# A graph-network kernel on one core: 21 gathered blocks instead of 23, two sorts moved into the second convolution, a table stored in parts, and a bias added by VectorE

### Which function is being tuned?

```python
i = edge_index[0]; j = edge_index[1]
edge_feat = jnp.concatenate([x[i], x[j] - x[i]], axis=-1)
h = jax.nn.relu(edge_feat @ W1 + b1)
messages = jax.nn.relu(h @ W2 + b2)
out = jax.ops.segment_sum(messages, j, num_segments=N_NODES)
return out / jnp.maximum(deg, 1.0)[:, None]
```

### Which lines change?

- **Which blocks are gathered.** Blocks 2, 4 and 6 of every seven: 21 gathered, 28 sorted; 301 groups and 2156 tiles. The indices of the gathers are computed in three pieces (`fetch_rows`), and ACT lays the targets of the gathered blocks in three.
- **Two sorts in `CONV2`.** Those of blocks 0 and 1 are interleaved with the matmuls of blocks 13 to 23; the other 26 stay in the 26 quads. Their small tiles lie in `pairs_d`.
- **The table by parts.** `table3_d` is stored in seven parts, five of them between the piece loads of `BY_SRC`. POOL waits for all seven.
- **The bias.** `b2_rows` holds the bias in all 128 partitions; DVE adds it while it moves the sums from PSUM to SBUF (`add_bias`), `high` and `rests` read SBUF, and the matmul L2603 and `bias_parts` are gone. The loops run one group further behind: `add_messages(n-4)`.

```diff
-GATHERED = range(3, BLOCKS, 2)
+GATHERED = [b for b in range(BLOCKS) if b % PER_BANK in (2, 4, 6)]
+EARLY_SORTS = 2
+TABLE_PARTS = 5
...
+            def store_sources(k):
+                of = slice(k * PER_BANK, (k + 1) * PER_BANK)
+                sp.wait_ge(dense_out, CHUNKS * (LAYERS - 1) + 2 * (k + 1))
+                sp.dma_start(table3_d.rearrange("(b p) f -> p b f", p=P)[:, of, :], x3(5)[:, of, :])\
+                    .then_inc(table3_stored, 16)
+
             sp.wait_ge(w_used, 2 * QUADS * PIECES)
             for i in range(QUADS * PIECES):
                 g, j = divmod(i, PIECES)
+                if j == 0 and g - 4 in PART_OF and PART_OF[g - 4] < TABLE_PARTS:
+                    store_sources(PART_OF[g - 4])
...
-            sp.wait_ge(dense_out, CHUNKS * LAYERS)
-            sp.dma_start(table3_d.rearrange("(b p) f -> p b f", p=P), x3(5)).then_inc(table3_stored, 16)
+            for k in range(TABLE_PARTS, NBANK):
+                store_sources(k)
...
-            pool.wait_ge(table3_stored, 16)
+            pool.wait_ge(table3_stored, 16 * NBANK)
...
+                    if p == CONV2:
+                        if b in (13, 20):
+                            act.wait_ge(recs_laid, 1)
+                            pair_records(b // 20)
+                        if b == 23:
+                            lay_grid(1)
+                        if b == 19:
+                            lay_grid(0)
+                        if b in (15, 19):
+                            keep_base(b // 19)
+                        if b == 22:
+                            keep_slots(1)
...
+                    if p == CONV2 and b in (14, 18):
+                        dve.wait_ge(recs_laid, 1)
+                        mark(b // 18)
+                    if p == CONV2 and b in (16, 20):
+                        rank_slots(b // 20)
...
+                        if p == CONV2 and s == 45 and b in (15, 19):
+                            sum_base(b // 19)
+                        if p == CONV2 and s == 10 and b in (18, 22):
+                            place(b // 22)
+                        if p == CONV2 and s == 10 and b in (19, 23):
+                            turn_grid(b // 23)
...
+            def add_bias(m):
+                nt = group_tiles(m)
+                dve.wait_ge(msg_sums, m + 1)
+                if m >= 3:
+                    dve.wait_ge(msg_ready, m - 2)
+                v.tensor_tensor(rest_e[:, m % 3, 0:nt * D].rearrange("p (t f) -> p t f", t=nt),
+                                bank(2 + m % 2)[:, 0:nt * D].rearrange("p (t f) -> p t f", t=nt),
+                                b2_rows[:, None, :].to_broadcast([P, nt, D]), ALU.add).then_inc(msg_biased, 1)
...
-            for n in range(EGROUPS + 7):
+            for n in range(EGROUPS + 8):
                 if 0 <= n - 1 < EGROUPS:
-                    rests(n - 1)
+                    add_bias(n - 1)
+                if 0 <= n - 2 < EGROUPS:
+                    rests(n - 2)
                 if n + 2 < EGROUPS:
                     mark_rows(n + 2)
-                if 0 <= n - 2 < EGROUPS:
-                    lowest_parts(n - 2)
+                if 0 <= n - 3 < EGROUPS:
+                    lowest_parts(n - 3)
...
                 if m >= 2:
-                    pe.wait_ge(msg_rest, m - 1)
-                mm(bank(2 + m % 2)[:, 0:nt * D], ones_b[0:3, :], b2_parts[0:3, 0:nt * D], start=True, stop=False,
-                   skip_group_check=True)
+                    pe.wait_ge(msg_biased, m - 1)
...
-                if 0 <= n - 3 < EGROUPS:
-                    add_messages(n - 3)
+                if 0 <= n - 4 < EGROUPS:
+                    add_messages(n - 4)
```

More of the change, by code:

```diff
@@ L319, in build, with low_home, base_s, rec_pairs @@
             .rearrange("p (k f n) -> p k f n", k=TPB, f=2)
-        assert SORT_AT + 4 * MARKS_B + R_B + V_B <= RECS_AT and REC_FIELDS_AT + 24 * P <= RECS_AT
+        assert SORT_AT + 4 * MARKS_B + R_B + V_B <= RECS_AT and REC_FIELDS_AT + 12 * P <= SORT_AT
         tail = tab[:, 1, BLOCKS * D + 2 * QUAD * P:].bitcast(BF16)
-        base_s = tail[:, 0:4 * BUCKETS].rearrange("p (a n two) -> p a n two", a=2, two=2)
-        rec_pairs = tail[:, 200:200 + 12 * TPB].rearrange("p (a k t two) -> p a k t two", a=2, k=3, two=2)
-        grid_b = tail[:, 632:632 + 4 * BUCKETS].rearrange("p (a n) -> p a n", a=2)
-        grid_t = tail[:, 832:832 + 2 * P].rearrange("p (a n) -> p a n", a=2)
+        beside = pairs_d[:, :, :, :].rearrange("p a b f -> p (a b f)").bitcast(BF16)
+        homes = (beside, tail)
+        base_of = [t[:, 0:4 * BUCKETS].rearrange("p (a n two) -> p a n two", a=2, two=2) for t in homes]
+        pairs_of = [t[:, 200:200 + 12 * TPB].rearrange("p (a k t two) -> p a k t two", a=2, k=3, two=2) for t in homes]
+        grid_of = [t[:, 632:632 + 4 * BUCKETS].rearrange("p (a n) -> p a n", a=2) for t in homes]
+        turned_of = [t[:, 832:832 + 2 * P].rearrange("p (a n) -> p a n", a=2) for t in homes]
+        low_early = beside[:, 1088:1088 + 2 * EARLY_SORTS * BUCKETS].rearrange("p (a n two) -> p a n two", n=BUCKETS, two=2)
+        def low_home(i):
+            return low_early[:, i] if i < EARLY_SORTS else slot_low[:, SORTED[i], :, :]
+        def base_s(i):
+            return base_of[i >= EARLY_SORTS][:, i % 2]
+        def rec_pairs(i):
+            return pairs_of[i >= EARLY_SORTS][:, i % 2]
+        def grid_b(i):
+            return grid_of[i >= EARLY_SORTS][:, i % 2]
+        def grid_t(i):
+            return turned_of[i >= EARLY_SORTS][:, i % 2]
         pieces = halfwords(0, PIECE_SLOTS * PIECE * QUAD * P).rearrange("p (a n) -> p a n", a=PIECE_SLOTS)
@@ L1663, in quad_blocks, with gathered_of @@
             return min(QUAD, BLOCKS - g * QUAD)
-        def gathered_of(k):
-            first, last = GATHERED[0] * TPB, (GATHERED[-1] + 1) * TPB
-            return recs[:, k, first:last + TPB].rearrange("p (b k) -> p b k", k=2 * TPB)[:, :, 0:TPB]
+        def gathered_of(k, j):
+            return recs[:, k, 0:BLOCKS * TPB].rearrange("p (i b t) -> p i b t", b=PER_BANK, t=TPB)[:, :, 2 + 2 * j, :]
         def group_tiles(m):
@@ L1739, in store_grid @@
                     with nc.allow_non_contiguous_dma(reason="slot rows of one target block"):
-                        sp.dma_start(grid_d[SORTED[i], :, f, :], grid_t[f * BUCKETS:(f + 1) * BUCKETS, i % 2, :])\
+                        sp.dma_start(grid_d[SORTED[i], :, f, :], grid_t(i)[f * BUCKETS:(f + 1) * BUCKETS, :])\
                             .then_inc(grid_stored[i % 2], 16)
+            for i in range(EARLY_SORTS):
+                store_grid(i)
             for n in range(2 * QUADS):
@@ L1904, in scalar_dense @@
             act.wait_ge(recs_laid, RCH)
-            pair_records(0)
+            act.wait_ge(slots_kept, EARLY_SORTS)
+            for i in range(EARLY_SORTS):
+                nc.scalar.copy(slot_low[:, SORTED[i], :, :], low_home(i))
+            pair_records(EARLY_SORTS)
             for p in (MEAN1, MEAN2):
@@ L1952, in middle @@
                 nc.scalar.copy(msg_e[:, m % MSG_SETS, 0:nt, 1, :],
-                               rest_e[:, m % 2, 0:nt * D].rearrange("p (t f) -> p t f", t=nt)).then_inc(msg_mid, 1)
-            for n in range(EGROUPS + 6):
+                               rest_e[:, m % 3, 0:nt * D].rearrange("p (t f) -> p t f", t=nt)).then_inc(msg_mid, 1)
+            for n in range(EGROUPS + 7):
                 if n < EGROUPS:
@@ L1959, in scalar_dense @@
                     high(n - 1)
-                if 0 <= n - 2 < EGROUPS:
-                    middle(n - 2)
-                k = part_over(n - 5)
+                if 0 <= n - 3 < EGROUPS:
+                    middle(n - 3)
+                k = part_over(n - 6)
                 if k is not None:
@@ L2179, in rank_slots @@
                 dve.wait_ge(marked, i + 1)
-                node(v.tensor_tensor(along(run), along(run), each(base_s[:, i % 2], TPB), ALU.add))
+                node(v.tensor_tensor(along(run), along(run), each(base_s(i), TPB), ALU.add))
                 node(v.tensor_tensor(run, run, h, ALU.mult))
@@ L2189, in rank_slots @@
                 of = [along(fields[:, :, f, :]) for f in range(2)]
-                pair = [each(rec_pairs[:, i % 2, k], BUCKETS) for k in range(3)]
+                pair = [each(rec_pairs(i)[:, k], BUCKETS) for k in range(3)]
                 v.tensor_tensor(of[0], ramp(iota_c[:, :], TPB), pair[0], ALU.is_equal).then_inc(hot_fields, 1)
@@ L2236, in vector_dense @@
             dve.wait_ge(recs_laid, RCH)
-            mark(0)
+            mark(EARLY_SORTS)
             for p in (MEAN1, MEAN2):
@@ L2624, in add_messages @@
                 last.then_inc(group_summed, 1)
-            for n in range(EGROUPS + 3):
+            for n in range(EGROUPS + 4):
                 if n < EGROUPS:
```

141 lines of the change are left out of this document (67 added, 74 removed).

### What does the profiler show before the change?

The page is one execution under the profiler, slowest core; times in us unless marked ns, Lnnn a source line. Parts: engine busy times, 40 slices in busy tenths (PEclk is TensorE's granted clock), DMA queues, the critical chain, the costliest instruction groups (busy, mean ns, idle before and its releaser), DMA issues. The chain is left out here.

```text
span 4228.3 us, 107905 instructions
## 1 busy us (share of the span) xinstructions
PE 3469.7 (82%) x47394; PEld 2519.8 (60%) x47395; DVE 2690.1 (64%) x4234; ACT 1560.5 (37%) x3476; POOL 1000.9 (24%) x992
## 2 busy tenths in 40 slices
PE   0666666665788888988999899979989998898888
PEld 0555555554666666887344434439977666676666
DVE  2877777776566676343556667773467665665666
ACT  0666676666265565000001000000024443443443
POOL 5110111000000000110000000000037777777774
PEclk7777777877699999998999899989989999999999
DMA  2788888888498989775999799969955555555552
GB/s 48 241 255 261 258 271 260 263 255 261 153 289 279 281 282 283 294 306 218 402 414 390 289 390 407 379 249 377 357 171 152 149 138 129 142 144 130 138 140 76
DMA packets 558450, 1048.74 MB, mean 248 GB/s; under 512 B 54312, under 2 KB 458344, under 8 KB 517528
## 3 DMA queue, kind: packets, MB, share of 16 engines
q1 hardware_dynamic: 524024, 985.15, 65.7%
q0 software_dynamic: 33952, 56.60, 6.8%
HBM read 721.79 MB, written 319.84 MB: 246 GB/s over the span
## 5 line engine op out<-in xcount | busy, mean ns | idle before, releaser
L1818 POOL DMA_INDIRECT tab<-table_d,qT x805 | 813.6, 1011 | 1441.4 <-DMA table_d<-tab 1193.0
L2510 PE MATMUL acc<-arena,tab 128*64 128x512 f32 (+1 forms) x2548 | 616.5, 592 | 17.6 <-DMA arena<-w_d 16.0
L762 PE MATMUL acc<-hot_c,hot_s 64*128 64x50 bf16 x12544 | 463.0, 200 | 154.8 <-issue 154.5
L707 ACT CAST a_line<-acc 128x392 bf16<-128x392 f32 x784 | 443.8, 568 | 364.7 <-PE acc L762 363.9
L758 PE MATMUL acc<-hot_c,hot_s 64*128 64x100 bf16 x6272 | 456.4, 225 | 128.1 <-issue 76.4
L762 PEld LDWEIGHTS acc<-hot_c,hot_s 64*128 64x128 bf16 x12544 | 419.4, 108 | 165.6 <-issue 165.5
L758 PEld LDWEIGHTS acc<-hot_c,hot_s 64*128 64x128 bf16 x6272 | 343.6, 101 | 244.9 <-issue 162.1
L707 ACT COPY w_line<-acc 128x392 f32<-128x392 f32 x784 | 452.4, 579 | 0.0
L2469 PE MATMUL acc<-tab,arena 128*128 128x192 bf16 x4802 | 441.5, 256 | 6.3 <-DVE r L2010 3.4
L2315 DVE SCALAR_TENSOR_TENSOR arena<-acc,arena 128x512 f32<-128x512 f32 (+2 forms) x297 | 188.9, 636 | 393.7 <-ACT arena L1945 390.2
L2469 PEld LDWEIGHTS acc<-tab,arena 128*128 128x128 bf16 x4802 | 418.9, 102 | 16.9 <-issue 5.6
(11 more groups left out here) (278 smaller groups left out, 5354.4 us busy)
## 6 DMA issues: line engine op xcount, KB each, us to landing
arena<-w_d SPq DMA_DIRECT2D x168, 1792.0 KB, 12.1
w_d<-w_line SPq DMA_DIRECT2D x49, 3136.0 KB, 17.2
arena<-a_d SPq DMA_DIRECT2D x98, 1568.0 KB, 8.1
arena<-grid_d SPq DMA_DIRECT2D x156, 512.0 KB, 4.0
a_d<-a_line SPq DMA_DIRECT2D x49, 1568.0 KB, 5.9
at_d<-arena SPq DMA_DIRECT2D x49, 1536.0 KB, 11.0
arena<-at_d SPq DMA_DIRECT2D x84, 896.0 KB, 9.3
arena<-tgt_rows_d SPq DMA_DIRECT2D x92, 256.0 KB
```

Source lines behind the costliest of these rows:

```text
L707: ins = nc.scalar.copy(to[:, :, :, i * WG:(i + 1) * WG], of[:, :, m, 0:BLOCKS, :])
L762: last = mm(to[h][:, CW:], hot_s[rows_of, o, j, :], hot_c[rows_of, o, OCT + 3 * j + part, :], start=False, stop=True, skip_group_check=True)
L1818: pool.indirect_dma_start(fetched3[:, a % FETCH_SETS, u, :], None, table3_d, bass.IndirectOffsetOnAxis(fetch_idx[:, at[0], at[1]:at[1] + 1 ...
L2510: last = mm(bank(6 + n % 2)[half, 0:cols], table[:, s * D:(s + 1) * D], w_pieces[:, i % W_SLOTS, d * QUAD * P:d * QUAD * P + cols], start= ...
```

### How fast was the old version?

| | |
|---|---|
| median of 3 runs | 4215.98 us (4211.51 to 4221.13) |
| the profiled execution | 4230.16 us, of it 4228.3 us from the first to the last instruction (the span) |
| busy, share of the span | PE 3469.7 us (82%), DVE 2690.1 (64%), ACT 1560.5 (37%), POOL 1000.9 (24%) |
| costliest group | L1818, 805 indirect gathers by POOL, 813.6 us |
| stages, from the start of the span (us) | `CONV2` about 1688 to 1985, the mean layers 2005 to 2865, `BY_SRC` 2865 to 3112, `EDGE` 3112 to the end |

### What was expected?

POOL's issue of gathers was taken to bound the edge stage, PE's matmuls the second convolution. Terms +26 - 8 - 82 - 21 = -85 us, taken from the median 4215.98, gave 4131 us; range 4100 to 4172.

### What happened to the run time?

Change in run time: -1.4%.

The changed kernel takes **4162.5 us** (median of 4 runs, 4141.1 to 4163.8) against 4217.1 before (4 runs, 4211.5 to 4221.1): a ratio of 0.986, 95% interval 0.9826 to 0.9893. Faster, as forecast, and inside the range (4100 to 4172), but 31 us above the predicted 4131. The profiled execution took 4162.51 us, its span 4160.3.

A forecast was written before the change was run, and what follows sets the result against it.

The forecast's parts named there:

- The bound: Edge stage: POOL's issue of gathers sets its length, before and after the change; 735 gathers take 980 us.
- DVE becomes the bound: Rival, edge stage: DVE needs 1025 us instead of POOL's 980, ending some 31 us later, 4162 us; 15%.
- stretches the gathers to 1.14 us: Rival, edge stage: fuller DVE lengthens gathers, deciding from 1.14 us mean; at 1.53 us spacing 4276 us; 5%.
- hidden sorts: Rival, second convolution: DVE's sorting finds cover in existing waits and costs 5 us instead of 26, 4110 us; 12%.
- Two sorts in the convolution: Second convolution: two added sorts make PE wait at four places, for marks and rankings; 26 us more.
- The earlier first gather: Start of edge stage: the first gather follows the last table part's store by 4.5 us, not 12.7; 8 us gained.
- Fewer gathers: Edge stage: 735 gathers instead of 805, at 1.333 us spacing, middle of 1.319 and 1.346; 82 us less.
- The end: After the last gather: 20.8 us remain instead of 41.4, with a landing of 2.48 us; 21 us less.
- The bias: Edge stage: moving it from PE to DVE saves nothing itself but lets PE, at 928 us, keep up with POOL.
- Costed at nothing: Table stores between piece loads, extra grid stores, index computation in parts, ACT's copies and removed bias preparation: 0 us.
- failed cover: If cover failed: some 2 us per table part for queued loads, some 3 us together for index, copies and bias preparation.
- The sum of -85: Whole kernel: the four terms together against the profiled execution; taken from the median, 4131 us, with 68%.

The follow-up runs named there:

- halved version: Changed kernel with the bias on DVE in even groups and on PE in odd ones, both early sorts spread, records turned a block later: 4105.2 us, ratio 0.9737.
- the longer timing: The changed kernel once more, unaltered, in more rounds against the kernel before: 4148.3 us (6 runs) against 4218.2 (11 runs), ratio 0.9829.

### Why was the prediction right, and where it was off?

**The bound.** Right: POOL's gathers set the edge stage after the change too (218.2 us issue, 3.8 for PE). Neither DVE (901 busy of 1014) nor PE (907) became the bound. The rivals that DVE becomes the bound, or stretches the gathers to 1.14 us, did not come; nor did hidden sorts.

**Two sorts in the convolution.** Right in place and size: +27.6 for 26, four waits of 3.65, 6.26, 1.54 and 7.22 us where 4.2, 6.2, 1.3 and 7.9 were counted. Spreading them took 15.2 us back, which shows that the cover per block was what lacked. The waits are 18.7 of the 27.6 us; PE's busy time in the stage grew by another 8.7 (270.25 for 261.58). One small slip: the first ranking's 10.85 us less 4.9 of cover are 5.9, not 6.2, and 6.26 was measured.

**The earlier first gather.** Right: 9.0 for 8; the last part landed in 3.7 us, 4.5 assumed. Storing the table whole put 9.1 us back.

**Fewer gathers.** The number of gathers and POOL as the bound held, and the term was mis-sized: 75.1 us for 82. The spacing was 1.343 us and not the middle value 1.333, close to the upper end of 1.346 that went with DVE's busy share. But that share was not the cause. With the rest taken twice, from PSUM or from SBUF, DVE is equally busy (886 and 890 us in the edge stage), and the gathers take 1.044 and 1.070 us. The Trainium skill (SBUF — State Buffer, "SBUF: two separate sides") makes the kind of DVE instruction and its operands decide, not DVE's busy time; this pair agrees with that. Averaged over the marks and lowest parts beside the gathers the stretch is only 0.13 to 0.18 ns per ns in these runs, since a gather is held up where it begins beside such an instruction, and for a part of it (the last section). The estimate put the extra stretch down to the added instructions as a whole. In the changed kernel the add itself holds nothing up, while the rest, which now reads SBUF, accounts for 105 stretched gathers and 19 us of stretch. Yet without both the gathers are just as long, 1042 ns, as the lowest parts and row marks then hold more of them up (290 for 168); so the 1037 ns are no simple sum, and why they come out at just this length stays open.

**The end.** 17.9 for 21: PE had the last gather's rows 4.5 us after the gather's end, where 2.48 were taken. That row counts from a gather's start; counted so it was 5.46 now. Why the rows took longer stays open.

**The bias.** "It is what lets PE keep up with POOL" failed. Its PE time was mis-sized: 928 us without the matmul, so 1014 with it. Measured were 907 and 981 busy us. The estimate took durations at a granted clock of 0.94, and both runs had 0.97; times 0.97/0.94 the two are 936 and 1012, so the clock is probably the reason. With the matmul and the loops of before the edge time is the same; with loops one group longer it was 8.9 us more than in the halved version. "The bias saves nothing by itself" held, and more: alone it costs 15 us of edge time.

**Costed at nothing.** Rightly, as far as the traces tell. The sums by source take 224.2 us before and 224.0 after, so the stores between the piece loads cost nothing there. From the second convolution to the sums by source 884.8 and 887.8 us pass in the kernel before and in the one with the bias alone, 880.6 to 888.3 in the kernels with two more sorts. The 2 and 3 us that were named for a failed cover are shown by no run.

**The time itself.** The sum of -85 compares with -74.4 in the four stages and -69.9 between medians in the longer timing. The forecast lay 31 us below the first median: 10.6 us from the sum's terms (7 gathers, 3 the end, 1.6 the sorts, less 1 for the start), the rest probably from what executions differ by ahead of the change (the last section).

### What carries over to other kernels?

Where an engine issues gathers without a break, the stage's length is their number times their spacing, and DVE work beside them enters the spacing by the kind of its operands: look at what reads only SBUF and at how many gathers begin beside it, not at DVE's busy share. Work put into a stage that another engine bounds is cheapest in pieces that fit between two hand-overs: two sorts, with rankings of 10.85 us each, cost 27.6 us whole and 12.3 with the rankings in thirds. Before a relief of one engine is priced, a kernel without the work itself (no bias at all) tells whether it was on the path.

### What did the runs show of the hardware beyond this?

**A dense layer at half clock, in some executions.** The first dense layer, ahead of all changed code, ran at 1.2 GHz throughout in some profiles and at 2.4 GHz in others. The busy time of two stretches of 10 us (columns as above; granted clock behind the counts), changed kernel:

```profile
1080.00:1090.00 10.00, 10.00 (x41) 8.34 (x42) 5.42 (x16) 1.64 (x4) 0.00 (x0) 0.50 0.50 207
1090.00:1100.00 10.00, 10.00 (x42) 8.67 (x43) 5.21 (x14) 1.42 (x3) 0.00 (x0) 0.50 0.00 0
```

and with the bias on PE:

```profile
1080.00:1090.00 10.00, 9.99 (x76) 8.31 (x75) 9.31 (x26) 2.76 (x6) 0.00 (x0) 1.00 0.35 148
1090.00:1100.00 10.00, 9.17 (x69) 7.76 (x70) 9.28 (x27) 2.50 (x5) 0.00 (x0) 1.00 0.01 2
```

In both PE had been idle for 20 us (19.99 and 19.64) before it began. The layer does 41 matmuls in 10 us or 76, and the first convolution begins at 1123.9 or 1103.4 us. Of the kernels before and after and the experiments, the profiles with the low clock there begin it between 1120 and 1128 us and those with the high one between 1102 and 1111. So 20 us of difference between two executions say nothing of a change, and stages are to be compared instead of ends. That the runs of 4141 and 4162 us of the changed kernel differ by this is likely, and not shown, as only one of them has a trace.

**A gather that is held up ends at a fixed time after a DVE instruction.** The gather of the earlier trace rows that took 1.23 us (3140.87 to 3142.10) ran beside a row mark; DVE's timeline, kernel before:

```profile
3141.23 0.74 DVE L2300 TENSOR_SCALAR arena<-arena,part_iota 128x2048 bf16<-128x2048 bf16 x1
```

The mark ends at 3141.97. Of the 130 gathers in that trace that have a row mark beside their usual end (0.943 us after their start), 50 are stretched, and all 50 end 0.11 to 0.13 us after the mark.

A second such place lies at a gather's start, and most stretched gathers are held up there. In the changed kernel a gather began beside a rest that writes in place (L2357):

```profile
3172.70 1.10 POOL L1844 DMA_INDIRECT tab<-table_d,qT  x1 [0.30 <-issue]
...
3172.30 0.68 DVE L2357 SCALAR_TENSOR_TENSOR arena<-arena 128x512 f32<-128x512 f32 x1
```

The rest ends at 3172.98 and the gather at 3173.80, 0.82 us later. In that trace 324 gathers begin beside a mark, the lowest parts or this rest (more than 0.05 us after its start and 0.15 before its end). All 324 end 0.80 to 0.83 us after that instruction, 104 of them after the rest, whichever instruction follows. Of the 70 that begin so beside the add, which reads PSUM, 68 take their usual time. In the kernel before, 232 of 236 that begin beside a mark or the lowest parts end so, and none of the 111 beside its rest, which reads PSUM.

By these two places all 351 stretched gathers of the changed kernel are accounted for (348 and 3) and all 323 of the kernel before (255 and 68). The stretch is therefore a wait for an instruction's end and not a slower pace. Which gathers it hits depends on how the two loops fall together: the same DVE instructions gave 1.042 us without bias and 1.023 with the bias on PE.
